# An embedding kernel with pair products: one more table looked up whole by one-hot matmuls, and the first gram interleaved with the last look-up alone

### Which function is being tuned?

```python
e = jnp.stack([tbl_0[ids[:, 0]], tbl_1[ids[:, 1]], ..., tbl_26[ids[:, 26]]], axis=1)   # 512 x 27 x 128
dot = jnp.einsum('bnd,bmd->bnm', e, e)
z = dot.reshape(512, 27 * 27)[:, idx]            # idx: the 351 pairs i < j
h = jnp.concatenate([z, dense_ctx], axis=1)      # 512 x 367
h = jnp.maximum(h @ W_top1 + b_top1, 0.0)        # 367 x 512
h = jnp.maximum(h @ W_top2 + b_top2, 0.0)        # 512 x 256
y = h @ W_top3                                   # 256 x 1
```

### Which lines change?

Table 6 is looked up for all four chunks, and table 19 alone remains partial. The gather of table 19 for chunk 0 joins that chunk's fourth batch, so there are 61 gathers in 16 batches. The four pieces of the first gram, two of which stood in the eleventh look-up, now all stand in the twelfth, behind its matmuls for rows 0 to 1, 2 to 3 and 4 to 5, and the turns are dealt out anew.

```diff
-LATE = 2
+LATE = 1
 PART_FROM = 1
...
-TURNS_AFTER = (0, 1, 1, 0, 1, 2, 0, 1, 1, 0)
+TURNS_AFTER = (0, 1, 1, 0, 1, 1, 0, 1, 1, 0, 1)
...
     look_from = [0] * (NO - LATE) + [PART_FROM * P] * LATE
     whole_gather = [[4, 21, 22, 24], [0, 1, 2, 3], [8, 9, 10, 11], [12, 13, 14]]
-    chunk_batches = [whole_gather + [sorted(one_hot[NO - LATE:])] * (c < PART_FROM) for c in range(CH)]
+    chunk_batches = [whole_gather[:-1] + [whole_gather[-1] + sorted(one_hot[NO - LATE:]) * (c < PART_FROM)] for c in range(CH)]
...
             turns(TURNS_AFTER[n])
-        n0, n1 = NO - 2, NO - 1
-        steps += [("look", n0, 0, 4)]
+        n1 = NO - 1
+        steps += [("look", n1, 0, 2), ("gram", 0, 0), ("look", n1, 2, 4), ("gram", 0, 1)]
         turns(1)
-        steps += [("gram", 0, 0), ("look", n0, 4, vq[n0]), ("gram", 0, 1)]
-        turns(1)
-        steps += [("look", n1, 0, 2), ("gram", 0, 2), ("look", n1, 2, 4), ("gram", 0, 3), ("products", 0, 0), ("compact", 0, 0),
-                  ("look", n1, 4, vq[n1])]
+        steps += [("gram", 0, 2), ("look", n1, 4, 6), ("gram", 0, 3), ("products", 0, 0), ("compact", 0, 0), ("look", n1, 6, vq[n1])]
         steps += [("zt", 0, 0)]
```

### Where does the old version spend its time?

The page is one execution under the profiler, slowest core; times in us unless marked ns, Lnnn a source line. Parts: engine busy times, 40 slices in busy tenths (PEclk is TensorE's granted clock), DMA queues, the critical chain, the costliest instruction groups (busy, mean ns, idle before and its releaser), DMA issues.

```text
span 100.9 us, 3578 instructions
## 1 busy us (share of the span) xinstructions
PE 95.2 (94%) x1520; PEld 79.6 (79%) x1520; DVE 63.2 (63%) x135; ACT 60.0 (59%) x118; POOL 63.8 (63%) x67
## 2 busy tenths in 40 slices
PE   6797999999999999999999999998999979998991
PEld 6684688888778888868998798887789858996980
DVE  4579999999999999999995072203700092208100
ACT  5249896998896997999745028211624333514251
POOL 6477778777777777778787777777777774000000
PEclk9999999999999999999999999999999999999999
DMA  2799759884785787954576511222222222000000
GB/s 47 242 272 193 232 117 255 203 245 112 203 239 93 229 244 148 258 139 103 139 208 157 101 52 44 57 63 57 59 50 60 59 55 59 7 0 6 0 0 1
DMA packets 7605, 12.13 MB, mean 120 GB/s; under 512 B 3840, under 2 KB 4480, under 8 KB 7590
## 3 DMA queue, kind: packets, MB, share of 16 engines
q1 hardware_dynamic: 5462, 7.77, 28.5%
q0 software_dynamic: 1984, 4.07, 17.5%
q10 hardware_dynamic: 144, 0.07, 0.3%
HBM read 11.90 MB, written 0.00 MB: 118 GB/s over the span
## 4 chain that ended last, share of the span: by engine, by line
PE 85%; DVE 8%; DMA 3%; ACT 2%; issue 1%; ACTq 0%
PE ps_acc L422 42%; PE ps_gram L477 12%; PE ps_acc L507 9%; PE ps_emb L458 7%; PE ps_acc L521 6%; DMA ids_sb<-in_ids 3%; PE ps_acc L532 2%; DVE z L607 2%; PE ps_emb L507 2%; PE ps_z L491 2%; DVE hot L592 1%; DVE hot L579 1%; PE ps_gram L507 1%; DVE zc L370 1%; ACT id_row L662 1%
## 5 line engine op out<-in xcount | busy, mean ns | idle before, releaser
L356 POOL DMA_INDIRECT emb<-in_tbl,ids_sb x62 | 62.2, 1003 | 20.4 <-issue 18.6
L422 PE MATMUL ps_acc<-hot,hi 125*128 125x512 f32 (+1 forms) x100 | 39.6, 398 | 0.7 <-DVE hot L592 0.7
L422 PE MATMUL ps_acc<-hot,lo 125*128 125x512 f32 (+1 forms) x100 | 38.0, 382 | 0.0
L592 DVE TENSOR_SCALAR hot<-id_row,cst 125x1024 fp32r<-125x1024 f32 x39 | 27.7, 766 | 0.8 <-ACT id_row L662 0.8
L422 PEld LDWEIGHTS ps_acc<-hot,hi 125*128 125x128 f32 x100 | 19.0, 190 | 4.7 <-DVE hot L592 0.9
L422 PEld LDWEIGHTS ps_acc<-hot,lo 125*128 125x128 f32 x100 | 18.9, 190 | 3.1 <-DVE lo L564 0.2
L646 ACT ACTIVATE emb_t<-ps_acc 128x512 f32<-128x512 f32 (+1 forms) x12 | 14.3, 1193 | 7.4 <-PE ps_acc L422 7.4
L607 DVE STREAM_TRANSPOSE z<-ps_gram 128x832 f32<-128x832 f32 (+2 forms) x5 | 4.4, 875 | 18.9 <-PE ps_gram L477 18.9
L564 DVE TENSOR_TENSOR lo<-table,hi 125x1024 fp32r<-125x1024 f32 (+2 forms) x14 | 15.3, 1094 | 0.0
L646 ACT ACTIVATE hi<-table 125x1024 fp32r<-125x1024 f32 (+2 forms) x14 | 13.8, 989 | 1.9 <-DMA table<-in_tbl 1.8
L477 PE MATMUL ps_gram<-emb_t 128*27 128x27 f32 x1024 | 12.6, 192 | 0.0
(11 more groups left out here) (51 smaller groups left out, 66.4 us busy)
## 6 DMA issues: line engine op xcount, KB each, us to landing
table<-in_tbl SPq DMA_DIRECT2D x8, 448.0 KB
table<-in_tbl SPq DMA_DIRECT2D x2, 560.0 KB
emb<-in_tbl,ids_sb POOLq DMA_INDIRECT x62, 3.7
table<-in_tbl SPq DMA_DIRECT2D x4, 224.0 KB
w<-in_W_top SPq DMA_DIRECT2D x4, 128.0 KB
table<-in_tbl SPq DMA_DIRECT2D x8, 52.0 KB
table<-in_tbl SPq DMA_DIRECT2D x2, 65.0 KB
table<-in_tbl SPq DMA_DIRECT2D x4, 26.0 KB
```

The costliest lines, as they stand in the source:

```text
L356: pool.indirect_dma_start(emb[:, t % ES, s, :], None, tables[f], bass.IndirectOffsetOnAxis(ap=index, axis=0)).then_inc(rows_in[t], 16)
L422: return pe.matmul(ps_acc[:, n % 2, b0:B], part[0:VP, n % PR, q, :], hot[0:VP, slot(n, q), q % IW, b0:B], start=(q == 0 and part is hi), s ...
L592: dve.tensor_scalar(hot[0:VP, slot(n, q0), k0:k1, b0:B], id_row[0:VP, n % IR, k0:k1, b0:B], row, None, ALU.is_equal).then_inc(hot_ready, 1)
```

### How fast was the old version?

| | |
|---|---|
| time, median of 3 | 102.42 us (102.40 to 102.52) |
| the profiled execution's own time | 102.77 us |
| its span in the profile | 100.9 us |
| TensorE matmuls busy | 95.2 us, 94% |
| VectorE busy | 63.2 us, 63%; from 10 to 50 us 39.8 of 40 us |
| ScalarE busy | 60.0 us, 59% |
| GpSimd busy (62 gathers) | 63.8 us; the last gather is issued at 83.77 us |
| granted TensorE clock | 1.00 of full speed throughout |
| TensorE's longest waits | 1.0 us for `warm`, 0.7 us for the compaction of chunk 2, 0.7 us for the identity, 0.4 us for a one-hot matrix |

### Faster or slower?

Run time went up by 1.3%.

The changed kernel takes 103.95 us (median of 4, 103.73 to 104.18) against 102.41 us: 1.54 us more. The recorded ratio is 1.0132 with a 95% interval of 1.0099 to 1.0164; the quotient of the two medians, 1.0150, lies in it. The prediction was 104.0 us. The profiled execution takes 103.94 us with a span of 102.1 us; TensorE is busy for 96.0 us, 0.8 us more, and the granted clock is 1.00, the 2.4 GHz level, throughout as before. GpSimd issues 61 gathers, the last at 82.20 us instead of 83.77 us, of which 0.37 us come from the longer head of the profile before.

The account below looks back on a forecast made before the run. TensorE was taken as the bound, its matmuls without a gap from 10 to 60 us. Terms 1.06 - 0.11 + 0.15 + 0.5 = +1.6 us, from 102.42 us to 104.0 us, range 103.3 to 104.6 us.

Parts of the forecast that it names:

- The wider matmuls: Eleventh look-up on TensorE: 20 matmuls over 512 columns instead of 384, 0.053 us more each, +1.06 us.
- The gather less: GpSimd's 61st gather ending some 1.25 us sooner frees nothing TensorE waits for; only one transpose goes, -0.11 us.
- The first gram piece's wait for the eleventh table's copy: First gram piece waits for a copy ending 1.68 us after the last matmul began, against 1.55 us covered: +0.15 us.
- the cover: Work between eleventh look-up and first gram piece: a 0.44 us turn, four narrow matmuls, the last matmul's 0.23 us; about 1.55 us.
- The product transposes' wait with four matmuls less ahead of them: Behind the last gram piece eight matmuls remain, not twelve, 0.70 us less; about 0.2 us was spare: +0.5 us.
- All ahead of work that hangs together to the end: The whole +1.6 us falls ahead of work that hangs together to the kernel's end.

Follow-up runs that it names:

- the order alone: Kernel before, still with two partial tables and 62 gathers, with the first gram's four pieces and turns placed as in the changed kernel: 103.37 us against 102.37 us.
- the one with the cover put back: Changed kernel with third and fourth gram pieces run together, so 12 matmuls stand behind the last piece instead of 8: 103.76 us against 102.37 us.

### Why was the prediction right, and where it was right by luck?

The prediction said 104.0 us, 1.6 us more than before; measured were 103.95 us, 1.54 us more. The main cause is the wider look-up: table 6's 20 matmuls cover 512 columns instead of 384, on an engine that has no gap to hide them in: before, TensorE was busy for 49.99 of the 50 us from 10 to 60 us. The waits that the new order makes around the first gram come second. (A look-up is a run of one-hot matmuls, the gram forms the pair products of a chunk of 128 samples in four pieces, and the compaction packs these products for the product transposes on TensorE.)

- **The wider matmuls, forecast +1.06 us: held.** With them alone in the old kernel, the stage up to chunk 0's product transposes grew by 1.10 us and the time by 1.28 us. In the changed kernel 36 matmuls of 512 columns run in 8.18 us, 0.227 us each; narrow ones add 0.175 us each. The granted clock is 1.00, that is 2.4 GHz. The Trainium skill, page "TensorE: Matmul & The Clock Gate", section "Wait — 56ns, not 53.3ns?", states that back-to-back matmuls start N / 2.4 GHz + about 2.5 ns apart at the 2.4 GHz clock, N being the columns; by it 128 columns more are 53.3 ns, an estimate from that page, and the trace agrees with 0.053 us. The same section's 215.7 ns for 512 columns differ from this kernel's 227 ns, and the measured one decides.
- **The gather less, forecast to be worth nothing but its transpose, -0.11 us: held.** The stretch that lost the transpose, from the first to the last broadcast of ids, became 0.12 us shorter. With a 62nd gather put back into the changed kernel, on GpSimd alone, the time was 103.69 us, no slower than without it.
- **The first gram piece's wait for the eleventh table's copy, forecast +0.15 us: right in kind, too small.** It was 0.29 us: ScalarE's copy of the eleventh looked-up table ended at 54.24 us and the piece started at 54.33 us, 0.56 us behind the matmul ahead of it where 0.27 us is usual. With the same order but the piece waiting for ten tables only, the gap was 0.27 us. The copy ended when forecast, 1.66 us after the last wide matmul began (forecast 1.68 us). What was mis-sized is the cover, 1.46 us instead of 1.55 us, since the four transposes of gathered rows that stand in it held TensorE for 0.35 us and not 0.44 us; and 0.09 us passed from the copy's end to the piece, for which the forecast had no term.
- **The product transposes' wait with four matmuls less ahead of them, forecast +0.5 us: right in kind, too small.** It was 0.83 us, by the start times of the eight matmuls and the transposes; the profile lists 0.68 us of it as idle. The forecast took the 0.2 us that were spare before as lasting; now VectorE began its transpose 0.30 us after the record of the last gram matmul ended (59.76 to 60.06 us; before 0.05 us), and its compaction took 0.83 us instead of 0.76 us. With the four matmuls put back behind the last piece, and two changes between look-up and gram less, the stage became 0.78 us shorter.
- **"All ahead of work that hangs together to the end", so that the sum would arrive unchanged: failed.** From chunk 0's product transposes to chunk 2's, with the same work, the changed kernel took 21.88 us and the old one 22.20 us: 0.32 us came back. They came back between the transposes of chunk 1 and chunk 2 (10.64 us instead of 11.14 us), where VectorE began on chunk 2's products 0.79 us after the last gram piece started instead of 1.32 us. The four pieces of the first gram held TensorE 0.12 us less as well; that is no gain of its own, since the last of them held it 0.14 us less, and VectorE's transpose came no sooner, 1.04 us after that piece's start instead of 0.93 us, so that TensorE waited instead. So the total was met because the two waits, 0.47 us larger than forecast, were nearly cancelled by 0.44 us that weren't forecast. That is luck.

How much of the 1.54 us belongs to which part can't be split to better than this. The wider look-up alone cost 1.28 us and the order alone 1.00 us, 2.28 us together. Up to chunk 0's transposes the sum is near (1.10 + 0.97 against 2.02 us), but by chance as far as is known: with the order alone a gap of 0.57 us that the trace doesn't explain stood inside a look-up, and the changed kernel has longer waits in its place. Most of the rest of the difference lies in the later stage (0.34 and 0.21 us longer alone, 0.32 us shorter in the changed kernel). With the four matmuls put back and a wait added ahead of that stage, by one or two more compactions, it went from 22.48 us to 22.11 us with one and to 22.68 us with two; so the cause of its length isn't known.

### What carries over to other kernels?

Where one engine runs without a gap, price a change by the start-to-start spacing of what it adds there: 20 matmuls x 0.053 us carried the sum, while the gather that it saved on another engine was worth nothing. When pieces of a dependent chain are moved between filler work, count the filler left behind the last piece against the chain's latency: moving four matmuls ahead of it, 0.70 us, came with a wait of 0.83 us. And an experiment that repairs one wait should be read by stages: here the repair saved 0.78 us where it acted, and the total moved from 103.95 to 103.76 us only.

### What did the runs show of the hardware that was not expected?

The same 64 gram matmuls, at a granted clock of 1.00, hold TensorE for 0.66 to 0.91 us, from their start to that of the next instruction, in the last piece of chunk 2 (changed kernel and the one with the cover put back). Gaps of 0.2 to 0.3 us that the trace puts down to "issue" appear in one kernel inside a look-up (57.58 us with the order alone), in another inside a gram piece of chunk 1 (68.58 us in the changed kernel), with the same work around them. Over eight kernels the stage between chunk 0's and chunk 2's product transposes took 21.71 to 22.68 us with unchanged work on TensorE. VectorE's transpose of the products began either 0.05 to 0.06 us or 0.29 to 0.36 us behind the record of the last gram matmul, in chunks 0 to 2 of these kernels 7 times the one and 17 times the other, and never between; in the profile before, the short one stands at chunk 0, in that of the changed kernel at chunk 2. So a difference of half a microsecond between two profiles of this kernel need not come from the edit.
